# Value products of two attention steps issued together, with four probability buffers

**Profile.** How to read it: one execution, slowest core, us unless ns; L and a number is a source line. 1 busy time by engine, 2 the same in 40 slices (tenths; PEclk the granted TensorE clock), 3 DMA queues, 4 the chain that set the end, 5 groups by cost and what they waited for, 6 DMA issues and landing times.

```text
span 1590.7 us, 23726 instructions
## 1 busy us (share of the span) xinstructions
PE 1457.4 (92%) x7753; PEld 644.1 (40%) x7754; DVE 869.4 (55%) x982; ACT 656.3 (41%) x1285; POOL 214.0 (13%) x381
## 2 busy tenths in 40 slices
PE   7898999999999998999979986799999999999990
PEld 4442222222222222222222243344444458887770
DVE  3487787778778787787866047723342211111114
ACT  2225777767767776777756711200000001111112
POOL 1110000000000000000021226000000103333330
PEclk9999999999999999999998998899999999999995
DMA  5336110011110111100150064502020239999976
GB/s 186 107 95 184 33 39 27 21 40 38 34 36 13 39 40 34 39 25 23 43 165 19 14 194 188 189 1 80 1 80 0 73 120 341 323 334 328 320 182 221
DMA packets 91988, 169.72 MB, mean 107 GB/s; under 512 B 10464, under 2 KB 32096, under 8 KB 90864
## 3 DMA queue, kind: packets, MB, share of 16 engines
q1 hardware_dynamic: 79216, 138.84, 27.9%
q0 software_dynamic: 5696, 12.78, 3.5%
q10 hardware_dynamic: 6976, 16.78, 2.7%
HBM read 128.19 MB, written 39.78 MB: 106 GB/s over the span
## 4 chain that ended last, share of the span: by engine, by line
PE 71%; DMA 9%; issue 6%; DVE 6%; SPq 3%; ACT 3%; POOL 1%; ACTq 0%; POOLq 0%; DVEq 0%
PE pair L744 14%; PE pair L760 13%; PE pair L699 11%; PE pair L1217 9%; DMA total<-e_out,dst_i 6%; PE pair L1448 6%; PE pair L1234 6%; PE pair L451 4%; PE pair L1458 3%; PE pair L1249 1%; ACT probs L841 1%; PE pair L918 1%; DVE x_out L995 1%; DMA Qa<-max_split 1%; DVE rowmax L817 1%
## 5 line engine op out<-in xcount | busy, mean ns | idle before, releaser
L817 DVE TENSOR_REDUCE rowmax<-pair 128x1 f32<-128x1024 f32 x512 | 604.1, 1217 | 160.1 <-PE pair L699 144.9
L841 ACT ACTIVATE probs<-pair 128x512 f32<-128x512 f32 x1024 | 537.5, 603 | 244.5 <-PE pair L760 241.7
L760 PE MATMUL pair<-Qa,Ka 99*128 99x512 bf16 x1024 | 389.8, 384 | 19.6 <-DMA Qa<-max_split 10.8
L699 PE MATMUL pair<-Ka,Qa 96*128 96x512 bf16 x976 | 373.6, 383 | 13.9 <-DVE max_full L822 13.9
L744 PE MATMUL pair<-probs,V_unit 128*32 128x512 f32 x2048 | 274.1, 607 | 7.8 <-ACT probs L841 5.1
L760 PEld LDWEIGHTS pair<-Qa,Ka 99*128 99x128 bf16 x1024 | 99.2, 98 | 330.7 <-ACT probs L841 218.9
L1217 PE MATMUL pair<-sx,wsgu 128*128 128x512 f32 (+1 forms) x384 | 174.0, 609 | 5.7 <-DVE s_hid L1281 5.5
L1448 PEld LDWEIGHTS pair<-xgT,wgu 128*128 128x128 f32 (+1 forms) x1536 | 164.3, 184 | 16.8 <-issue 15.3
L1448 PE MATMUL pair<-xgT,wgu 128*128 128x96 f32 (+1 forms) x1536 | 164.0, 267 | 1.2 <-ACT xgT L1482 1.2
L699 PEld LDWEIGHTS pair<-Ka,Qa 96*128 96x128 bf16 x976 | 96.0, 98 | 107.2 <-issue 27.0
L1264 ACT ACTIVATE s_sig<-pair 128x512 f32<-128x512 f32 (+1 forms) x24 | 14.3, 596 | 237.9 <-PE pair L1217 129.2
(11 more groups left out here) (146 smaller groups left out, 886.6 us busy)
## 6 DMA issues: line engine op xcount, KB each, us to landing
wgu<-in_L_ffn_w_gate_up SPq DMA_DIRECT2D x32, 1408.0 KB, 13.7
wd<-in_L_ffn_w_down SPq DMA_DIRECT2D x32, 512.0 KB, 7.4
o_raw<-o_sb SPq DMA_DIRECT2D x32, 256.0 KB, 2.1
q_parts<-qk_split SPq DMA_DIRECT2D x48, 128.0 KB
Qa<-q_parts SPq DMA_DIRECT2D x32, 192.0 KB
wd<-in_L_ffn_w_down SPq DMA_DIRECT2D x32, 192.0 KB, 9.7
x_in<-in_L_attn_hidden_state SPq DMA_DIRECT2D x4, 1024.0 KB, 6.8
Qa<-q_parts SPq DMA_DIRECT2D x32, 128.0 KB
```

Source lines behind the costliest of these rows:

```text
L699: mm = nc.tensor.matmul(pair[n % 2][:, half * 512:(half + 1) * 512], Qa[buf][0:KR, qb, h, qt * P:(qt + 1) * P], Ka[buf][0:KR, half * 512:( ...
L760: mm = nc.tensor.matmul(bank(4 + (buf + n) % 3), Ka[buf][0:KM, kt * P:(kt + 1) * P], Qa[buf][0:KM, qb, h, :], start=True, stop=True)
L817: nc.vector.tensor_reduce(rowmax[qb][:, n:n + 1], tile[:], AX.X, ALU.max).then_inc(s_reduced, 1)
L841: nc.scalar.activation(probs[s % 2][:, h, :], bank(4 + (buf + n) % 3), ACT.Exp).then_inc(exp_done, 1)
```

**Starting point.**

| | before |
|---|---|
| device time, median of 3 runs | 1598.02 us |
| profiled execution, span | 1590.7 us |
| TensorE (PE) busy | 1457.4 us, 92% |
| VectorE (DVE) busy | 869.4 us, 55% |
| ScalarE (ACT) busy | 656.3 us, 41% |
| of 160 to 740 us (attention): PE / DVE / ACT busy | 555.67 / 456.20 / 410.20 of 580 us |
| granted TensorE clock in that stretch | 1.00 |

**Computes.**

```python
scores = jnp.einsum('bhqd,bhkd->bhqk', q, k) / jnp.sqrt(jnp.float32(HD))
probs = jax.nn.softmax(scores, axis=-1)
out = jnp.einsum('bhqk,bhkd->bhqd', probs, v)
```

**Modification.** The value products no longer come once per step after the second score tile, but twice over in each even step, after the third score tile: those of the two steps before. `probs` has four buffers instead of two, and the copy of a finished output half moves to the next step's first tile. The other edits move buffers of later stages in SBUF.

```diff
+PR = 4
...
+        probs += [sb(f"probs{k}", [P, REP, BLK], F32, st1) for k in range(2, PR)]
...
                 for h in range(REP):
                     last = nc.tensor.matmul(bank(7)[32 * h:32 * h + 32, :], V_unit[buf][:, kt, :],
-                                            probs[s % 2][:, h, :], start=(kt == 0), stop=(kt == QT - 1),
+                                            probs[s % PR][:, h, :], start=(kt == 0), stop=(kt == QT - 1),
                                             tile_position=(0, 32 * h))
...
                     stream(s, 0)
                     st(s, 1)
                     stream(s, 1)
-                    if s > 0:
-                        pv(u, s - 1, buf)
-                    elif not first:
-                        pv(u - 1, STEPS - 1, (buf + 2) % 3)
                     st(s, 2)
+                    if s % 2 == 0:
+                        for a in (2, 1):
+                            if s > 0:
+                                pv(u, s - a, buf)
+                            elif not first:
+                                pv(u - 1, STEPS - a, (buf + 2) % 3)
                     stream(s, 2)
                     st(s, 3)
                     stream(s, 3)
...
-            pv(UNITS - 1, STEPS - 1, (UNITS - 1) % 3)
+            for a in (2, 1):
+                pv(UNITS - 1, STEPS - a, (UNITS - 1) % 3)
...
-                    if not (first and s < 2):
-                        act.wait_ge(pv_done, STEPS * u + s - 1)
+                    if not (first and s < PR):
+                        act.wait_ge(pv_done, STEPS * u + s - PR + 1)
...
-                        nc.scalar.activation(probs[s % 2][:, h, :], bank(4 + (buf + n) % 3), ACT.Exp).then_inc(exp_done, 1)
-                        if s == 0 and h == 2 and not first:
+                        nc.scalar.activation(probs[s % PR][:, h, :], bank(4 + (buf + n) % 3), ACT.Exp).then_inc(exp_done, 1)
+                        if s == 1 and h == 0 and not first:
                             copy_o(u - 1, 1)
-                        if s == QT and h == 2:
+                        if s == QT + 1 and h == 0:
                             copy_o(u, 0)
```

More of the change, by code:

```diff
@@ L173, in build @@
         logitT = [sb(f"logitT{k}", [P, P], F32, st3) for k in range(2)]
+        sb("beside_probs", [P, 3584], F32, st3)
         num = [sb(f"num{k}", [P, HC, BLK], F32, st3) for k in range(2)]
@@ L190, in build @@
         st4 = ExitStack()
+        s_sum = [sb("s_sum0", [P, BT, H], F32, st4)]
+        s_sig = [sb(f"s_sig{k}", [P, BLK], F32, st4) for k in range(2)]
+        sb("beside_sig", [P, 512], F32, st4)
         sx = [sb(f"sx{k}", [P, HC, BLK], F32, st4) for k in range(2)]
         sx_rows = sb("sx_rows", [P, BT, H], F32, st4)
-        s_sig = [sb(f"s_sig{k}", [P, BLK], F32, st4) for k in range(2)]
         s_hid = sb("s_hid", [P, NSF, BLK], F32, st4)
-        s_sum = [sb(f"s_sum{k}", [P, BT, H], F32, st4) for k in range(2)]
+        s_sum.append(sb("s_sum1", [P, BT, H], F32, st4))
         st4.close()
```

**After the run.** Run time went up by 2.3%.

| | before | after |
|---|---|---|
| device time, median of 4 runs | 1596.7 us | 1632.7 us |
| ratio after / before, 95% interval | | 1.0227 [1.0203, 1.0251] |
| profiled execution, span | 1590.7 us | 1631.6 us |
| first to last transposed score tile (start) | 125.8 to 908.3 us | 126.3 to 946.4 us |
| of 160 to 740 us: PE / DVE / ACT busy | 555.67 / 456.20 / 410.20 us | 537.01 / 422.61 / 392.23 us |

The kernel became 36 us slower. The attention, from the first transposed score tile to the last, went from 782.5 to 820.1 us, 37.6 us longer, so the loss lies there. In the fixed stretch of 580 us all three engines are less busy than before: the time is lost in waits, not in more work.

What follows compares the result with a forecast made beforehand. TensorE was taken as bound by its own stream, VectorE close behind; after joining, starved VectorE makes two steps 6.24 us, 0.54 more, over about 122 pairs 66 us slower: 1664 us, range 1635 to 1690.

Steps and rivals of the forecast that it cites:

- The main cause: Joined block: with only two score buffers VectorE runs dry for 1.9 us, then four row maxima must fit into two steps.
- The gain on TensorE: Value products joined on TensorE: a joined pair occupies 1.90 us, two steps take 5.51 us instead of 5.70, gaining 0.19 us.
- the price of the wait: TensorE waiting for VectorE's maxima: two steps take 6.24 us, 0.54 more than now; about 122 pairs, 66 us.
- The way to the other side: Maxima absorb the gap, the joined block's 0.19 us gain stands for 128 pairs: 1574 us; faster by over 0.3%: 0.08.

**Why the prediction was right in its direction and too high in its size.**

The forecast was 1664 us (1635 to 1690), slower; measured were 1632.7 us, slower by 36 us where 66 were forecast, just under the range.

- **The main cause, as forecast: VectorE is starved and then holds TensorE up.** The prediction said that the joined block (sixteen value products in a row, where two blocks of eight stood) leaves VectorE without tiles, as only two score buffers exist, and that four maxima in a row then set the pace of two steps. The profile after shows it: VectorE idle 1.49 us, then four maxima in 4.62 us, and TensorE held 0.38 and 0.24 us at the halves that need a freed buffer; two plain steps take 6.11 us instead of 5.70. With each maximum over half its columns, and nothing else changed, the joined kernel takes 1575.7 us, and two plain steps 5.45 us; the same cut in the kernel before is worth 4.6 us only. With the exponentials halved instead, it stays at 1630.4 us. With the joining alone undone it takes 1589.6 us, so the joining costs 43 us.
- **The gain on TensorE: right, somewhat undersized.** Forecast were 0.19 us per pair of steps; with the waits for VectorE gone, two plain steps take 5.45 us where they took 5.70, a gain of 0.25. The block takes 1.86 us (1.90 forecast). The Trainium skill (TensorEngine Tiling (Array Packing), section Tiling Modes) says that a change of the tiling mode, not merely of the tile, drains TensorE. The trace is in line with that: the value products are in another mode than the score tiles, and half as many changes come with 0.25 us less per pair. How much of it is the drain, no run here separates.
- **The step that failed: the price of the wait, 0.54 us in each of 122 pairs, 66 us.** It was too high for two reasons, and a term was left out. First the period: 6.24 us was forecast, 6.11 measured, 0.41 more than before. TensorE goes on after the second maximum 3.27 us after the block's end (401.95 to 405.22), not 3.37, mainly since it goes on 0.07 us after a maximum and not 0.14 us as after the copy of the maxima, from which the forecast took the figure; the block is 0.04 us shorter. That is 0.13 us in 122 pairs, 16 us.
- Second, the pairs are not alike. In one of four TensorE turns the maxima (6.42 us before) and waits for VectorE's copy of them. There the new wait partly takes the place of the old one: the pair rose by 0.21 us to 6.63, not by 0.41. Over 30.5 stretches of four pairs that is another 6 us, and 66 less 16 and 6 leaves about the 43 us that the joining costs. The forecast took a period from one clean stretch and multiplied it by every pair.
- **The term left out: the new places of the value products and of the copy of a finished output half.** Before the change one more pair of four held a wait for ScalarE, late by that copy (5.90 to 6.11 us). With the joining alone undone this pair takes 5.72 us, so the other edits had taken the wait away, and the joining then cost it 0.39 us, about as much as a plain pair. Against that kernel the joining costs 0.41, 0.21, 0.41 and 0.39 us in four pairs, 1.42 where four times 0.54, 2.16, were counted; 30.5 times 1.42 is the 43 us. The other edits give back 5.7 us: with the joining alone undone the time is 0.9962 [0.9945, 0.998] of that before. Which of the two places does it, no run here separates.
- **The way to the other side** that the prediction named, 1574 us if the maxima absorbed the gap, is near what the kernel with halved maxima takes (1575.7 us), but partly by chance. The joined block's gain was real and was lost to VectorE. But in that run a plain pair gains 0.25 us and not 0.19, the profiled attention gets 12.8 us shorter (769.7 for 782.5) where 24 were counted, and the halved maxima also let the attention start 2.2 us earlier.

**What to carry to other kernels.**

An engine that feeds others through a small ring of buffers also sets how evenly they can work. Joining its work into longer blocks saves its own switches, here 0.25 us per pair of steps. But VectorE, busy for 2.36 of every 2.85 us and with two buffers, could not make up for a gap of 1.49 us. So before joining, compare the block with what the consumer still has in its buffers, not with its share of idle time. No run here varied the number of score buffers, so how many would have been enough is open. And when a period has been worked out from one clean stretch, look at the stretches that are not clean: where TensorE already stood still for the turn of the maxima, the joining cost 0.21 us instead of 0.41.

The Trainium skill (Perfetto Trace Analysis, section Identifying Performance Opportunities) advises to improve the most-contended engine first. By busy time that was TensorE here, 555.67 of 580 us. With VectorE's maxima halved, it did get 0.25 us per pair cheaper; but as the kernel stood it got slower, because the longer block starved VectorE and TensorE then waited for it.

**What the runs showed of the hardware.**

- Sixteen value products in one block take 1.86 us from the first to the next score matmul, two blocks of eight take 1.00 us each; with one way in less, a joined pair saves 0.25 us.
- After a row maximum that it waited for, TensorE goes on about 0.07 us later (404.02 to 404.09 after the change); after the copy of the maxima it was 0.14 us (407.80 to 407.94 before).
- A row maximum over 512 columns takes 0.69 us, over 1024 columns 1.21 us, so about 0.17 us of each does not shrink with the columns (2 x 0.69 less 1.21, an estimate from these two rows).
